# Row sums on ScalarE, premade incidence chunks and no plain-f32 products in a three-layer graph kernel

## The diff under test

- The row sums of layer two on VectorE and their folding products on TensorE go. A second copy of the adjacency in its natural layout is read instead, and ScalarE sums its rows with the accumulating output of a copy: 16 row tiles in pieces of 128 x 1024 during layer one, 16 in pieces of 128 x 2048 during the last layer.
- In layer two 67 incidence chunks (the lists `MADE`) are made by VectorE, stored, and loaded ready in the last layer; it was 12.
- No chunk is multiplied as plain f32: `g_whole`, its store and its loads go, and all 128 chunks of the last layer are split.
- The accumulating DMA serves one chunk per block, 8 in all; it was 28.
- In the last layer VectorE makes the incidence three chunks ahead (`AHEAD`). Norms and degrees are worked out in groups of blocks, and all loops are unrolled.

```diff
-WHOLE = range(1, NC, 4)
-WHOLE_FIRST = range(3 * NC // 8, NC - NC // NB)
-ADDED = WHOLE
-ADD_RING = 4
-PRE = (3, 11)
-PRE_FROM = 2
+MADE = [(0, 3, 6, 8, 9, 11, 12, 14)] + [(0, 2, 4, 6, 8, 10, 12, 14), (0, 2, 4, 5, 7, 9, 11, 13, 14)] * 3
+MADE += [(0, 2, 4, 6, 8, 10, 12, 14)]
+ADDED = [10] + [9, 10] * 3 + [9]
+ADD_RING = 2
+AHEAD = 3
+STEP_ALONE = 8
+ROW_TILES = N // P
+EARLY_TILES = ROW_TILES // 2
+EARLY_PARTS, LATE_PARTS = 4, 2
+def early_at(j):
+    return NC + 1 + (107 * j) // (EARLY_PIECES - 1)
+def late_at(j):
+    return 2 + 3 * j
...
+            def load(n):                                     # SyncE
...
+                    sp.wait_ge(hi_ready, old + 1)
+                    sp.wait_ge(lo_ready, old + 1)
+                    if old < CHUNKS:
+                        sp.wait_ge(acc_step, old + 1)
+                    if CHUNKS <= old < 2 * CHUNKS and is_made(old):
+                        k = made_number(old)
+                        sp.wait_ge(made_ready, k + 1)
+                        load_chunk(n)
+                        sp.dma_start(inc_mem[k, :, :], made_place[made_slot(k)]
+                                     ).then_inc(made_stored[made_slot(k)], 16)
+                        return
+                load_chunk(n)
+            def load_early_rows(j):
+                if j == 0:
+                    sp.wait_ge(w_lo_ready, 4)
+                if j >= 2:
+                    sp.wait_ge(rows_used, j - 1)
+                tile, part = j // EARLY_PARTS, j % EARLY_PARTS
+                sp.dma_start(rows_early[j % 2], adj_rows[tile, :, part * EARLY_W:(part + 1) * EARLY_W]
+                             ).then_inc(rows_full[j % 2], 16)
+            for n in range(NC, 3 * CHUNKS):
+                load(n)
+                while early < EARLY_PIECES and early_at(early) + 1 <= n:
+                    load_early_rows(early)
+                    early += 1
+                while n >= 2 * CHUNKS and late < LATE_PIECES and late_at(late) + 4 <= n - 2 * CHUNKS:
+                    load_late_rows(late)
+                    late += 1
...
+            def sum_early(j):                                # ScalarE
+                tile, part = j // EARLY_PARTS, j % EARLY_PARTS
+                act.wait_ge(rows_full[j % 2], 16 * (j // 2 + 1))
+                nc.scalar.activation(rows_early[j % 2], rows_early[j % 2], ACT.Copy,
+                                     accum_out=early_sums[:, tile, part:part + 1]).then_inc(rows_used, 1)
...
+            def make_chunk(n):                               # VectorE, layer two
...
+                nc.vector.scalar_tensor_tensor(out=wide(place), in0=wide(raw_at(n)), scalar=0.0, in1=scale_of(q),
+                                               op0=ALU.is_gt, op1=ALU.mult).then_inc(made_step, 1)
+                split_chunk(n)
+                dve.wait_ge(made_step, k + 1)
+                nc.vector.tensor_tensor(place, raw_at(n), place, ALU.add).then_inc(made_ready, 1)
+            def incidence(n):                                # VectorE, last layer
+                first = 2 * CHUNKS
+                if n < 3 * CHUNKS and not is_made(n):
+                    step(n)
+                    if n < first + STEP_ALONE and not is_added(n):
+                        add(n)
+                if n > first + STEP_ALONE and not is_made(n - 1) and not is_added(n - 1):
+                    add(n - 1)
...
             def products(n):                                 # TensorE
-                if whole(q, layer, c):
-                    for s in range(CT):
-                        for f in range(K):
-                            ins = nc.tensor.matmul(main[:, half, f, :],
-                                                   g_whole[:, c * CT + s, f * P:(f + 1) * P],
-                                                   raw_at(layer, c)[:, s * BW:(s + 1) * BW],
-                                                   start=c + s == 0, stop=ends and s == CT - 1)
-                else:
+                pe.wait_ge(hi_ready, n + 1)
+                pe.wait_ge(lo_ready, n + 1)
+                parts = (hi_at(n), lo_at(n))
+                for f in range(K):
+                    for s in range(CT):
+                        g = [m[layer_of(q) % 2][:, c * CT + s, f * P:(f + 1) * P] for m in (g_hi, g_lo)]
+                        ins = three(main[:, q % 2, f, :], g, [part[:, s * BW:(s + 1) * BW] for part in parts],
+                                    c + s == 0, ends and s == CT - 1)
```

More of the change, by code:

```diff
@@ L130, in gnn_kernel @@
         ones_r = sb("ones_r", [P, 2], f32r)
+        with ExitStack() as early:
+            row_early = sb("row_early", [P, P], f32, early)
         stats = sb("stats", [P, 2 * IT, 6])
@@ L223, in gnn_kernel, with layer_of @@
         ones_ready = sem("ones_ready")
-        stats_seen = sem("stats_seen")
-        block_seen = sem("block_seen")
-        pre_seen = sem("pre_seen")
         block = ctx.enter_context(nc.Block())
[L231 to L241, removed]
+        W_ORDER = [(1, WB), (0, WA_1), (2, WA_2), (3, WB)]
+        w_raw = [xblk[:, n, :].rearrange("p (k d) -> p k d", k=K) for n in range(2)]
+        w_raw += [nat[:, 2 * n:2 * n + 2, :] for n in range(2)]
+        def layer_of(q):
+            return q // NB
         def head_chunks(b):
@@ L250, in head_part @@
             return h_head[:, part, b % HEAD_RING, :]
[L252 to L262, removed]
-        def tiles(b):
-            return bass.ds(b * IT, IT)
-        W_ORDER = [(1, WB), (0, WA_1), (2, WA_2), (3, WB)]
-        w_raw = [xblk[:, n, :].rearrange("p (k d) -> p k d", k=K) for n in range(2)]
@@ L271, in gnn_kernel @@
-        w_raw += [nat[:, 2 * n:2 * n + 2, :] for n in range(2)]
[L273 to L285, removed]
@@ L330, in made_before @@
[L330 to L350, removed]
@@ L352, in sums @@
[L352 to L386, removed]
+        def tiles(b):
+            return slice(b * IT, (b + 1) * IT)
+        def raw_slot(n):
+            return n % (HYPER_RING if n >= 2 * CHUNKS else RING)
@@ new lines, in lo_free, with is_made, made_number, made_slot @@
+        def lo_free(n):
+            if n >= 2 * CHUNKS + LO_RING:
+                return max(2 * CHUNKS, n - HYPER_LO_RING + 1)
+            return n - LO_RING + 1
+        def is_made(n):
+            return n % NC in MADE[n // NC % NB]
+        def made_number(n):
+            n %= CHUNKS
+            return sum(len(MADE[b]) for b in range(n // NC)) + MADE[n // NC].index(n % NC)
+        def made_slot(k):
+            return 0 if k < 2 else k % 2
+        def made_uses(k):
+            return sum(made_slot(a) == made_slot(k) for a in range(k + 1))
@@ new lines, in gnn_kernel, with is_added, steps, sums @@
+        MADE_ALL = sum(len(m) for m in MADE)
+        def is_added(n):
+            return n % NC == ADDED[n // NC % NB]
+        def steps(n):
+            return sum(not is_made(a) for a in range(2 * CHUNKS, n + 1))
+        def sums(n):
+            return sum(not is_made(a) and not is_added(a) for a in range(2 * CHUNKS, n + 1))
+        def step_at(n):
+            b = n // NC % NB
+            if is_added(n):
+                return step_added[:, b % ADD_RING, :]
+            if n < 2 * CHUNKS + STEP_ALONE or sums(n) % 2:
+                return acc[:, :]
+            return step_more[:, :]
@@ new lines, in load_chunk @@
+            def load_chunk(n):
+                q, c = n // NC, n % NC
+                source = adj_t[q % NB, c, :, :]
+                if layer_of(q) == HYPER and is_made(n):
+                    k = made_number(n)
+                    sp.wait_ge(made_stored[made_slot(k)], 16 * made_uses(k))
+                    source = inc_mem[k, :, :]
+                sp.dma_start(raw_at(n), source).then_inc(raw_full[raw_slot(n)], 16)
+            for n in range(RING):
+                load_chunk(n)
+            def load(n):
+                m = n - 2 * CHUNKS
+                if RING <= m < HYPER_RING:
+                    sp.wait_ge(chunk_done, 2 * CHUNKS)
+                else:
+                    old = n - (HYPER_RING if m >= HYPER_RING else RING)
+                    if 0 <= m < RING:
+                        old = 2 * CHUNKS - RING + m
+                    sp.wait_ge(hi_ready, old + 1)
[9 more added lines that the diff above has]
+                        return
+                load_chunk(n)
@@ L441, in _ @@
                     if c + RING < NC:
-                        load(0, GRAPH_1, 0, c + RING)
-            def one(q, layer, b, half):
-                for c in range(NC):
-                    load(q, layer, b, c)
-            blocks(sp, one)
+                        load(c + RING)
+            early = late = 0
+            for n in range(NC, 3 * CHUNKS):
[6 more added lines that the diff above has]
+                    late += 1
             for k in range(K):
@@ L463, in _, with load_h @@
                                     base=0, pattern=[[-1, P]], channel_multiplier=1).then_inc(const_step, 1)
-            def load_h(q, layer, b, k):
```

(244 more changed lines are left out.)

615 lines of the change are left out of this document (263 added, 352 removed).

## What the kernel has to compute

```python
def gc_layer(x, adj, W):                       # W is 512 x 256
    return concatenate([x, adj @ x], axis=1) @ W

h = maximum(layernorm(x), 0)
h = relu(gc_layer(h, adj, W1))                 # layer one
h = relu(gc_layer(h, adj, W2))                 # layer two
x = x + h
cur = maximum(layernorm(x), 0)                 # the last (hypergraph) layer
head = (adj > 0).astype(f32)
head = head / maximum(sqrt(sum(head * head, axis=-1)), 1e-12)
inc = adj + head                               # the incidence matrix
x = x + (inc @ cur) / sum(inc, axis=-1)
```

## The kernel as it stood

| what | value |
|---|---|
| time, median of 3 runs | 1230.74 us (1228.86 to 1230.88) |
| span of the profiled execution | 1232.2 us |
| TensorE (PE) busy | 1198.0 us, 97% |
| VectorE (DVE) busy | 1083.3 us, 88% |
| ScalarE (ACT) busy | 441.4 us, 36% |
| DMA moved | 292.64 MB, mean 237 GB/s |
| hardware DMA queue (SyncE's loads) | 220.75 MB, 49.7% of the 16 engines' span |
| software DMA queue (GpSimd's) | 71.35 MB, 21.3% |
| one chunk load | 512 KB, 4.1 us to landing (into `raw`) |

### Profiler output for the unedited kernel

How to read it: one execution, slowest core, us unless ns; L and a number is a source line. 1 busy time by engine, 2 the same in 40 slices (tenths; PEclk the granted TensorE clock), 3 DMA queues, 4 the chain that set the end, 5 groups by cost and what they waited for, 6 DMA issues and landing times.

```text
span 1232.2 us, 16754 instructions
## 1 busy us (share of the span) xinstructions
PE 1198.0 (97%) x5266; PEld 948.1 (77%) x5266; DVE 1083.3 (88%) x1151; ACT 441.4 (36%) x490; POOL 91.0 (7%) x150
## 2 busy tenths in 40 slices
PE   4999999999999999999999999997999999999998
PEld 4888888888888888888888888885466766776766
DVE  6978878788788878989999999999999989989996
ACT  5653334344343343434444344342222223222221
POOL 1000000000000000001001000001011101011110
PEclk9999999999999999999999999999999999999999
DMA  9665665665656656668677686688587888888893
GB/s 339 226 238 190 220 227 183 238 213 196 222 178 242 212 201 240 214 222 304 219 262 261 227 287 239 244 271 333 172 274 232 263 250 249 260 253 257 240 272 128
DMA packets 82539, 292.64 MB, mean 237 GB/s; under 512 B 8992, under 2 KB 9024, under 8 KB 82496
## 3 DMA queue, kind: packets, MB, share of 16 engines
q1 hardware_dynamic: 62768, 220.75, 49.7%
q0 software_dynamic: 19728, 71.35, 21.3%
HBM read 241.70 MB, written 35.68 MB: 225 GB/s over the span
## 4 chain that ended last, share of the span: by engine, by line
PE 80%; DVE 11%; DMA 4%; issue 4%; ACT 0%; DVEq 0%; POOL 0%; SPq 0%; POOLq 0%
PE main L1068 24%; PE main L1070 23%; PE main L1069 23%; PE main L1156 6%; DMA raw<-adj_t 2%; DVE raw L899 2%; DVE acc L892 2%; DVE lo L755 1%; PE made L1070 1%; PE made L1069 1%; PE made L1068 1%; DVE step_more L892 1%; DVE raw_more L899 1%; DVE lo_more L755 1%; DMA raw_more<-step_added 1%
## 5 line engine op out<-in xcount | busy, mean ns | idle before, releaser
L1068 PE MATMUL main<-hi,g_hi 128*128 128x512 f32 x1392 | 558.2, 401 | 11.2 <-DVE lo_more L755 5.9
L1069 PE MATMUL main<-hi,g_lo 128*128 128x512 f32 x1392 | 542.7, 390 | 0.0
L700 ACT ACTIVATE hi<-raw 128x1024 fp32r<-128x1024 f32 x302 | 315.6, 1059 | 507.7 <-DMA raw<-adj_t 219.3
L1070 PE MATMUL main<-lo,g_hi 128*128 128x512 f32 x1208 | 471.3, 390 | 0.0
L755 DVE TENSOR_TENSOR lo<-raw,hi 128x1024 fp32r<-128x1024 f32 x279 | 341.1, 1223 | 71.0 <-PE main L1070 68.2
L1068 PEld LDWEIGHTS main<-hi,g_hi 128*128 128x128 f32 x1392 | 261.9, 188 | 77.2 <-issue 22.0
L1069 PEld LDWEIGHTS main<-hi,g_lo 128*128 128x128 f32 x1392 | 261.8, 188 | 58.5 <-issue 6.7
L1070 PEld LDWEIGHTS main<-lo,g_hi 128*128 128x128 f32 x1208 | 227.1, 188 | 48.1
L833 DVE TENSOR_TENSOR acc<-acc,raw 128x1024 f32<-128x1024 f32 x120 | 146.3, 1219 | 0.3 <-DMA raw<-adj_t 0.2
L828 DVE SCALAR_TENSOR_TENSOR acc<-raw,acc 128x1024 f32<-128x1024 f32 x112 | 136.5, 1219 | 0.0
L700 ACT ACTIVATE hi<-raw_more 128x1024 fp32r<-128x1024 f32 x46 | 48.8, 1061 | 143.9 <-DVE raw_more L899 142.5
(11 more groups left out here) (123 smaller groups left out, 934.9 us busy)
## 6 DMA issues: line engine op xcount, KB each, us to landing
raw<-adj_t SPq DMA_DIRECT2D x308, 512.0 KB, 4.1
raw_more<-adj_t SPq DMA_DIRECT2D x64, 512.0 KB, 7.3
h_old<-h_mem POOLq DMA_DIRECT2D x32, 512.0 KB, 4.8
h_mem<-h_head SPq DMA_DIRECT2D x16, 512.0 KB, 4.1
h_mem<-h_new POOLq DMA_DIRECT2D x8, 1024.0 KB, 8.4
raw<-step_added POOLq DMA_DIRECT2D x14, 512.0 KB, 5.5
raw_more<-step_added POOLq DMA_DIRECT2D x14, 512.0 KB, 5.3
inc_mem<-pre SPq DMA_DIRECT2D x12, 512.0 KB, 3.4
```

Of the source, the lines that this page charges most:

```text
L700: nc.scalar.activation(hi[:, slot(q, layer, c, HI_RING), :], raw_at(layer, c), ACT.Copy).then_inc(hi_ready, 1)
L1068: nc.tensor.matmul(dest, stationary[HI], moving[HI], start=start, stop=False)
L1069: nc.tensor.matmul(dest, stationary[LO], moving[HI], start=False, stop=False)
L1070: return nc.tensor.matmul(dest, stationary[HI], moving[LO], start=False, stop=stop)
```

## On the chip

Slower: a run takes 1.2% more time than it did.

The changed kernel takes 1244.2 us (median of 4, 1242.53 to 1249.75) against 1230.1 us of the kernel before (median of 4): a ratio of 1.0119, 95% interval 1.0098 to 1.0139. It is slower by 1.2%, where 1197 us had been forecast.

What follows compares the result with a forecast made beforehand. TensorE was taken to bound the kernel nearly everywhere: 1230.7 - 25.6 (chunks now split) - 6.3 (row-sum products) - 6 (idle time) + 4 (new stalls) = 1197 us, range 1186 to 1217.

Steps and rivals of the forecast that it cites:

- The work taken off TensorE: 36 chunks go from plain f32 to split, -25.6 us; layer two's fp32 row-sum products go, -6.3 us.
- New short stalls, 4 us: Short stalls that the change would newly bring, no place named: +4 us.
- VectorE about as full as now: Layer two: 16 sums per block fewer, 7 more chunks of two 1.22 us passes; about as full as 115.4 of 120 us.
- Half of the idle time at the seam and in the last layer back, 6 us: Of 6.6 + about 5 us idle there, half returns, as premade chunks spare VectorE a step and an add: -6 us.
- The DMA load as the thin spot: Last layer: about 117 MB in 350 us, 335 GB/s, against 258 GB/s today, which scales to 300 GB/s full.
- its other way: DMA stays at 258 GB/s, last layer 453 us instead of about 400, time about 1275 us; no separate chance given.
- Row sums on ScalarE: No time term for ScalarE's sums; only 67 MB of row copies counted, in the DMA load.

## Afterwards

### Why the prediction was wrong

The forecast was 1197 us, faster than 1230.7; the kernel took 1244.2 us, slower. The main cause is waits of engines that work in order for DMA transfers to land, where the change gave those transfers too little lead: VectorE in layer two for the stores of the incidence chunks made there (two slots for 67 chunks), VectorE at the start of layer two for the store of layer one's last features, and ScalarE in the last layer for the accumulating transfers. This is shown: with four slots, with adds on VectorE in place of the 8 accumulating transfers, and with the new slots free of the wait for the features, and with nothing else changed, the kernel took 1192.78 us. The unrolled code, the row copies and the stores are all still in that run, so none of them is the cause by itself.

- **The work taken off TensorE: right.** The forecast took 25.6 us for 36 chunks from plain f32 to split, and 6.3 us for the row-sum products of layer two. With the three waits gone, layer two with the seam (up to the first product of the last layer) lasts 384.2 us against 391.1 before (-6.9), and the last layer 355.8 against 391.0 (-35.2, with idle time that went there). Over the whole kernel TensorE is then busy 34.9 us less than before (1163.1 against 1198.0), at the same granted clock of 0.997.
- **"New short stalls, 4 us": the step that failed.** The forecast put this term in without a row behind it, and it had no term for the clock. With 6 us of idle time taken back and 4 us added, TensorE was to stand idle 2 us less than before; it stood 67.9 us instead of 34.2, 34 us more. Then the clock: its mean grant fell from 0.997 to 0.983. As its lower level (1.2 GHz) is half of the upper (2.4 GHz), that is 2 x 0.017 x 1248 = 42 us at the low clock against 2 x 0.003 x 1232 = 7 us, and matmuls started 0.42 us apart there instead of 0.23. By this estimate the clock cost some 17 us more, and TensorE's busy time in the change lies 17.0 us above that of the run with the three waits gone (1180.1 against 1163.1). Idle time and clock together, 51 us, less the 34.9 us of work that went, give 16 us, the difference of the two profiled spans (1248.0 against 1232.2). The Trainium skill, in "TensorE: Matmul & The Clock Gate", section "HAM oscillation — how this bites in real kernels", reckons throttled time at a penalty of half of it; the trace nearly agrees, as 0.42 against 0.23 us is a penalty of 45%.
- **"VectorE about as full as now": wrong in what it concluded.** The forecast summed VectorE's passes in layer two, and they fit: VectorE was busy 321.9 of 388 us there, and 347.7 with the three waits gone, against 362.4 before. What the sum doesn't hold is when a pass may start. A made chunk needs one of two slots; at full pace a chunk is made about every 384.2 / 67 = 5.7 us, so each slot comes round about every 11.5 us. Into that must fit VectorE's work on the chunk and the issue of the store (3.95 us in one case read from the trace, from the start of the step at 585.16 to the issue at 589.11) and the landing, 6.5 us at the median and up to 10.0 us: 10.5 us at the median, 14 us at the longest. The step into the slot stands ahead of the next split in VectorE's order, so a late store stops the split, too. With four slots and every byte stored the kernel took 1220.0 us, without the stores 1218.0: the wait was the price, not the bytes.
- **"Half of the idle time at the seam and in the last layer back, 6 us": wrong for the change.** The seam got one gap of 9.3 us, as the last layer's first step writes into `acc`, one of the two slots, and `acc`'s last store landed 7.1 us after VectorE was ready for the step. With the three waits gone TensorE stood idle 29.1 us in all (1192.2 - 1163.1), 5 us less than before, but this did not come from the seam: its longest gap there was 3.1 us, against 2.0 before.
- **The DMA load as the thin spot: wrong about the mechanism.** The forecast named as its other way a DMA that delivers no more than 258 GB/s, with a last layer of 453 us and a time of 1275 us. It did not come: the last layer moved 338 GB/s over 280 us, about what the forecast said it would need (335), and more than the 300 GB/s to which the forecast had scaled the old rate at a full share. With adds on VectorE in place of the accumulating transfers it moved 342 GB/s, and TensorE was busy 278.5 of 280 us; in layer two the fastest run had the highest share, 0.92. What the runs show of a cost of the fuller DMA is later landings: 9.2 us at the median for an accumulating transfer, against 6.5 us with the late half of the row copies left out and 5.4 us before the change. VectorE makes the step three chunks ahead, an estimated 3 x 2.72 = 8.2 us at full pace, which covers a landing of 6.5 us but not one of 9.2 us. Left out alone, either the late row copies or the accumulating transfers (with adds on VectorE for them) brought the last layer from 374 us to 352 and 354. The Trainium skill, in "DMA: Bandwidth & Descriptors", section "Queues, rings and completion order", has each DMA engine take turns between the queues that have work for it, packet by packet; the longer landing fits that, but no run here shows the turns themselves.
- **Row sums on ScalarE: right that they cost little.** Layer one reads half of the row copies at no cost (446.7 us to its end against 446.2), and in the last layer ScalarE waited 72.0 us for row pieces in the run with four slots and without the accumulating transfers, while that layer took 356.0 us, as in the fastest run (355.8).

### What to carry to other kernels

When work is moved from one engine to stores and loads, sum not only busy times and bytes, but each buffer's cycle: the time between two uses of a slot must cover the write, the issue and the slowest landing, here 10 us and not the 3.4 us that a store of a made chunk took before the change. In an engine that works in order, an operation that may wait for a DMA should not stand just ahead of one that feeds the bounding engine. Where all engines of a stage stand idle at times, the stage may be short of slots or of lead, and not of bandwidth; adding slots with the bytes unchanged tells the two apart in one run. Here that run raised the DMA share of layer two from 0.85 to 0.91 and made layer two 27 us shorter.

### What was not expected of the hardware

In the runs with four slots the DMA engines were busy for 0.91 to 0.92 of 388 us in layer two, at 309 to 317 GB/s, with TensorE busy 98 to 99% of that time; with adds on VectorE the DMA moved 342 GB/s over 280 us of the last layer, with TensorE busy 99%. Behind a single gap of 3.5 us (at 598.25 us in the change) TensorE's matmuls started 0.42 us apart for a few microseconds; over layer two the granted clock came to 0.97 in the change, and to 1.00 in the run with the three waits gone.
